# Channel attention: PE sums the exponentials of five of eight heads in PSUM, flip and projection share a bank

### Which function is being tuned?

```python
def _L3_attn_ref(x, w_qkv, b_qkv, w_proj, b_proj):
    B, L, C = x.shape            # 4, 3136, 128
    H, hd, scale = 8, C // 8, C ** (-0.5)
    q, k, v = jnp.split(x @ w_qkv + b_qkv, 3, axis=-1)
    q, k, v = (to_heads(q), to_heads(k), to_heads(v))      # (B, H, L, hd)
    attn = (q * scale)[..., :, None] * k[..., None, :]     # (B, H, L, 16, 16)
    attn = jax.nn.softmax(attn, axis=-1)
    out = jnp.einsum('bhlij,bhlj->bhli', attn, v)
    out = out.transpose(0, 2, 1, 3).reshape(B, L, C)
    return out @ w_proj + b_proj
```

### Which lines change?

`BY_PE` is 5 * 16 = 80 of the 128 rows of a token's scores. PE sums the exponentials of these rows in 16 matmuls with the identity, one for each of the 16 elements, which accumulate in a PSUM bank `ps_s`. VectorE reduces the other 48 rows and all 128 weighted ones, and takes the reciprocal in two parts, one from PSUM. To have a bank for the sums, flip and projection share the bank `ps_o`; the projection moves in PE's turn ahead of the sums, and the addition to the tokens moves in VectorE's turn ahead of the reduction.

```diff
+    BY_PE = 5 * HD
-        terms = sb("terms", [BT, EVERY, 2, P, HD])
-        sums = sb("sums", [BT, 2, 2, P])
+        terms = sb("terms", [BT, EVERY, 2 * P, HD])
+        sums = sb("sums", [BT, 2, 2 * P])
-        ps_t = ps("ps_t", [P, 512])
-        ps_p = ps("ps_p", [P, 512])
+        ps_s = ps("ps_s", [P, 512])
+        ps_o = ps("ps_o", [P, 512])
+        ps_t, ps_p = ps_o[:, 0:P], ps_o[:, 2 * P:3 * P]
+        pe_sums = ps_s[0:BT, 0:BY_PE]
 # PE, after the projection of q, k, v and ahead of the lowering
+                    k, rk = j - 5, (r + 3) % EVERY
+                    if live(k):
+                        wait(pe, copied, k + 1)
+                        pe.matmul(ps_p[:, 0:BT], w["proj"][:, :], turned[:, rk % 2, :], start=True, stop=True).then_inc(out_ready, 1)
+                    k, rk = j - 2, (r + 2) % EVERY
+                    if live(k):
+                        wait(pe, grown, 2 * k + 2)
+                        wait(pe, inverted, k)
+                        for n in range(HD):
+                            m = pe.matmul(pe_sums, w["ident"][0:BT, 0:BT], terms[:, rk, 0:BY_PE, n],
+                                          start=(n == 0), stop=(n == HD - 1))
+                        m.then_inc(pe_reduced, 1)
 # PE, after the lowering
                     k, rk = j - 4, r
                     if live(k):
                         wait(pe, normed, k + 1)
-                        wait(pe, copied, k)
+                        wait(pe, added, k)
                         pe.transpose(ps_t[:, 0:BT], head_out[:, rk % 2, :], w["ident"][0:BT, 0:BT]).then_inc(flipped, 1)
-                    k, rk = j - 5, (r + 3) % EVERY
-                    if live(k):
-                        wait(pe, copied, k + 1)
-                        wait(pe, added, k)
-                        pe.matmul(ps_p[:, 0:BT], w["proj"][:, :], turned[:, rk % 2, :], start=True, stop=True).then_inc(out_ready, 1)
 # ScalarE, ahead of the exponentials
                         wait(act, reduced, k - 3)
+                        wait(act, pe_reduced, k - 3)
 # VectorE, after the score of block j
-                    k, rk = j - 2, (r + 2) % EVERY
-                    if live(k):
-                        wait(dve, weighted, k + 1)
-                        wait(dve, normed, k - 1)
-                        dve.tensor_reduce(sums[:, rk % 2, :, :], terms[:, rk, :, :, :], AX_X, ALU.add).then_inc(reduced, 1)
-                        wait(dve, reduced, k + 1)
-                        dve.reciprocal(inv[:, rk % 2, :], sums[:, rk % 2, 0, :]).then_inc(inverted, 1)
                     k, rk = j - 5, (r + 3) % EVERY
                     if live(k):
                         wait(dve, out_ready, k + 1)
                         ...
+                    k, rk = j - 2, (r + 2) % EVERY
+                    if live(k):
+                        wait(dve, weighted, k + 1)
+                        wait(dve, normed, k - 1)
+                        dve.tensor_reduce(sums[:, rk % 2, BY_PE:2 * P], terms[:, rk, BY_PE:2 * P, :], AX_X, ALU.add).then_inc(reduced, 1)
+                        wait(dve, pe_reduced, k + 1)
+                        dve.reciprocal(inv[:, rk % 2, 0:BY_PE], pe_sums)
+                        wait(dve, reduced, k + 1)
+                        dve.reciprocal(inv[:, rk % 2, BY_PE:P], sums[:, rk % 2, BY_PE:P]).then_inc(inverted, 1)
```

More of the change, by code:

```diff
@@ L1416, in channel_attention_stage @@
         reduced, inverted, normed = sem("reduced"), sem("inverted"), sem("normed")
+        pe_reduced = sem("pe_reduced")
         flipped, copied, out_ready, added = sem("flipped"), sem("copied"), sem("out_ready"), sem("added")
@@ L1490, in body @@
                         wait(act, reduced, k - 3)
+                        wait(act, pe_reduced, k - 3)
                         for s in range(2):
                             wait(act, lowered, 2 * k + 1 + s)
-                            act.activation(terms[:, rk, 0, s * P // 2:(s + 1) * P // 2, :].rearrange("p i j -> p (i j)"),
+                            act.activation(terms[:, rk, s * P // 2:(s + 1) * P // 2, :].rearrange("p i j -> p (i j)"),
                                            half_score(s), ACT.Exp, scale=float(P) ** -0.5).then_inc(grown, 1)
@@ L1566, in body @@
                         wait(pool, grown, 2 * k + 2)
-                        pool.tensor_tensor(terms[:, rk, 1, :, :].rearrange("p (h i) j -> p h i j", h=HEADS),
-                                           terms[:, rk, 0, :, :].rearrange("p (h i) j -> p h i j", h=HEADS),
+                        pool.tensor_tensor(terms[:, rk, P:2 * P, :].rearrange("p (h i) j -> p h i j", h=HEADS),
+                                           terms[:, rk, 0:P, :].rearrange("p (h i) j -> p h i j", h=HEADS),
                                            heads(qkv[:, rk, 2 * P:3 * P]).unsqueeze(2).broadcast_to([BT, HEADS, HD, HD]),
@@ L1574, in body @@
                         wait(pool, flipped, k - 1)
-                        pool.tensor_tensor(head_out[:, rk % 2, :], sums[:, rk % 2, 1, :], inv[:, rk % 2, :], ALU.mult).then_inc(normed, 1)
+                        pool.tensor_tensor(head_out[:, rk % 2, :], sums[:, rk % 2, P:2 * P], inv[:, rk % 2, :], ALU.mult).then_inc(normed, 1)
                 each(pool, body)
```

### Where does the old version spend its time?

How to read it: one execution, slowest core, us unless ns; L and a number is a source line. 1 busy time by engine, 2 the same in 40 slices (tenths; PEclk the granted TensorE clock), 3 DMA queues, 4 the chain that set the end, 5 groups by cost and what they waited for, 6 DMA issues and landing times. The chain is left out here.

```text
span 11214.2 us, 118046 instructions
## 1 busy us (share of the span) xinstructions
PE 9028.3 (81%) x33048; PEld 5123.8 (46%) x33048; DVE 8118.7 (72%) x8629; ACT 5089.7 (45%) x9595; POOL 6138.4 (55%) x3720
## 2 busy tenths in 40 slices
PE   6888878888778888788887899898979786777777
PEld 3333333333333333333333899746454543443434
DVE  7999979999889999699997211162727273876967
ACT  4555536555455555355553010254545441333344
POOL 5999949999769999499996000101010001442523
PEclk9999989999989999899998999898989897667677
DMA  3333323333233333133333000364545544000000
GB/s 112 112 101 113 118 77 105 118 111 101 90 118 101 108 120 107 75 120 114 101 110 111 0 0 0 123 187 136 160 156 146 174 122 138 3 12 15 0 15 6
DMA packets 315744, 1046.49 MB, mean 93 GB/s; under 512 B 36709, under 2 KB 52397, under 8 KB 309942
## 3 DMA queue, kind: packets, MB, share of 16 engines
q1 hardware_dynamic: 315290, 1041.42, 29.9%
HBM read 835.63 MB, written 205.65 MB: 93 GB/s over the span
## 5 line engine op out<-in xcount | busy, mean ns | idle before, releaser
L835 POOL TENSOR_TENSOR sc_g<-sc_h,sc_cs 128x784 f32<-128x784 f32 x2048 | 3749.0, 1853 | 250.0 <-DVE sc_h L796 127.6
L624 PE MATMUL sc_ps_y<-sc_g,ident 128*128 128x392 f32 x8192 | 3113.3, 517 | 106.5 <-DVE y L769 98.6
L796 DVE TENSOR_TENSOR_SCAN sc_h<-sc_a,sc_state,sc_slot 128x784 f32<-128x784 f32 x1216 | 2245.8, 1847 | 52.0 <-ACT sc_a L700 8.8
L624 PEld LDWEIGHTS sc_ps_y<-sc_g,ident 128*128 128x128 f32 x8192 | 1539.9, 199 | 1240.1 <-issue 261.9
L828 POOL TENSOR_TENSOR sc_dbu<-sc_du,sc_bs 128x784 f32<-128x784 f32 x832 | 1542.6, 1854 | 99.1 <-DVE sc_du L759 99.1
L796 DVE TENSOR_TENSOR_SCAN sc_h<-sc_slot,sc_state,sc_dbu 128x784 f32<-128x784 f32 x832 | 1523.9, 1832 | 49.2 <-POOL sc_dbu L828 31.5
L615 PE MATMUL sc_slot<-sc_stk,w_sel 96*128 96x512 bf16 (+1 forms) x2432 | 617.1, 335 | 968.1 <-DVE sc_h L796 967.9
L700 ACT ACTIVATE sc_slot<-sc_delta,w_A 128x784 f32<-128x784 f32 x832 | 763.3, 917 | 1388.9 <-DVE sc_h L796 1387.4
L777 DVE TENSOR_TENSOR sc_slot<-sc_du,sc_slot 128x784 f32<-128x784 f32 x1216 | 1169.3, 962 | 150.6 <-PE sc_slot L615 149.6
L700 ACT ACTIVATE sc_a<-sc_delta,w_A 128x784 f32<-128x784 f32 x1216 | 1132.9, 937 | 12.1 <-DVE sc_h L796 9.8
L615 PEld LDWEIGHTS sc_slot<-sc_stk,w_sel 96*128 96x128 bf16 x2432 | 168.1, 97 | 1646.0 <-DVE sc_h L796 1441.4
(11 more groups left out here) (305 smaller groups left out, 13401.7 us busy)
## 6 DMA issues: line engine op xcount, KB each, us to landing
sc_cs<-scan_rows SPq DMA_DIRECT2D x1024, 392.0 KB, 3.8
sc_bs<-scan_rows SPq DMA_DIRECT2D x448, 392.0 KB, 4.8
similarities<-ra_grown SPq DMA_DIRECT2D x112, 784.0 KB, 4.7
rb_prob<-similarities SPq DMA_DIRECT2D x112, 784.0 KB, 5.4
similarities<-ra_grown SPq DMA_DIRECT2D x112, 588.0 KB, 5.0
rb_prob<-similarities SPq DMA_DIRECT2D x112, 588.0 KB, 5.0
ex_up<-in_w SPq DMA_DIRECT2D x16, 1024.0 KB, 9.6
ex_down<-in_w SPq DMA_DIRECT2D x16, 1024.0 KB, 7.5
```

Of the source, the lines that this page charges most:

```text
L624: m = pe.matmul(ps_y[:, j, 0:HCH], w["ident"][:, :], g[:, i % GR, j * HCH:(j + 1) * HCH], start=(n == 0), stop=(n == NST - 1))
L796: dve.tensor_tensor_scan(h[:, i % HR, order], decays[:, order], inputs[:, order], state[:, k, s:s + 1], ALU.mult, ALU.add).then_inc(h_read ...
L835: pool.tensor_tensor(g[:, i % GR, :], h[:, i % HR, :], cs[:, n, :], ALU.mult).then_inc(g_ready, 1)
```

### How fast was the old version?

| what | before |
|---|---|
| median of three runs | 11208.55 us (11203.28 to 11214.08) |
| profiled execution, its own time | 11215.84 us |
| its span | 11214.2 us |
| busy PE / VectorE / ScalarE / GpSimd | 81% / 72% / 45% / 55% |
| VectorE's reduction, L1540 | 493.8 us in 112 instructions |
| PE's lowering, L1461 | 406.3 us in 896 instructions |
| GpSimd's weighting, L1567 | 506.2 us in 112 instructions |

### Faster or slower?

New time over old: 1.0731, so slower.

The changed kernel takes 12024.98 us (median of four runs, 12018.73 to 12061.3) against 11209.4 us before (median of four): a ratio of 1.0731, 95% interval 1.0711 to 1.0752, or 816 us more. The profiled execution took 12061.3 us, its span is 12059.9 us.

The account below looks back on a forecast made before the run. VectorE bounded the kernel before; the change would close a 16.1 us loop through PE's sums, 7.5 us more for each of 112 blocks. That 840 us, less perhaps 80, gave 11,960 us, range 11,580 to 12,120.

Parts of the forecast that it names:

- The loop: Channel attention: sums, lowering, exponential, score, addition, reduction, reciprocals and handovers follow one another with nothing hidden, 16.1 us a turn.
- one tie: PE's sums of block j-2 wait until VectorE has inverted block j-3, because their bank is single; no size given separately.
- The sums: PE's 16 fp32 matmuls of 80 columns, 32 passes at about 0.17 us each, 5.6 us in the loop.
- The 40 ns: Start time added to each 80-column pass of PE's sums, on top of 1.6 ns a column.
- the 80 us taken off: Stretches at the upper level and the ends of each image were to take perhaps 80 us off the 840.
- the loop's loss: At PE's mostly low clock, 7.5 us more for each of 112 blocks, 840 us.
- The lower end: If PE's clock rose to full, sums and lowering would halve: loop 11.4 us, loss 310 us; range from 11,580 us.
- One reading: In the kernel before, PE's lowering matmuls and the exponentials were said to run under VectorE's 4.41 us reduction.
- The other side: PE's sums find room beside VectorE's work, saving 1.3 us per block, 145 us in all: 11,060 us; chance of faster 0.03.

### Why was the prediction right, and which step of it failed?

**Main cause.** PE's sums stand with all their length in a closed loop: sums, lowering (the subtraction of each row's bound), exponential, the next score, and back over VectorE's turn to the next sums. VectorE, the engine that was to be relieved, waits 875.7 us in it. With 15 of the 16 matmuls left out, the sums are 5.6 us shorter and the turn 5.7 us (16.19 to 10.48), and the kernel took 11401 us: some 620 of the 816 us are the length of the sums in this loop, and 193 us stay without it, with the flip (the transpose of the result) still waiting 2.71 us for the addition in the bank that it shares. It is the place that puts them there: with the lowering moved ahead of the sums, and everything else of the change kept, the time fell from 12025 to 11188 us (ratio to the kernel before 0.9981, 0.9967 to 0.9996).

That last run changed two things at once. It opened the loop, and it left PE without a gap, at a granted clock of 1.00 in place of 0.55. No run separates the two. An estimate from the rows: in a turn of 16.27 us at the lower clock PE had 13.57 us of work, so at that clock an open loop could win at most 2.7 us a turn, 300 of the 837 us, and the kernel would still be some 550 us slower than before. By this estimate the larger part came with the clock, which was full only in the run in which PE had no gap.

**The loop was forecast term by term, and it came.** The prediction closed the loop through VectorE's inversion of the sums and put the turn at 16.1 us in place of 8.64; the trace has 16.29 by starts in the turn read, median 16.19. The time, 12025 us, lies 65 us over the forecast of 11960.

**The step that failed: one tie where there were two.** The prediction named one wait that closes the loop: the sums wait for the inversion, "because the bank is single". There was a second of nearly equal length. The bank that flip and projection share makes the flip wait for the addition, which follows the score; the projections of q, k, v and of the output follow the flip, and the sums follow them. With the sums' bank freed 3.4 us earlier in VectorE's turn the kernel still took 11964 us; with the shared bank freed early it took 12005 us; with both, 11594 us. The changed wait of the flip (from `copied` to `added`) has no place in the prediction. Its sum did not suffer: the tie that it did name holds the turn at 16.03 us by itself, as the run with the shared bank freed early shows. That the second was no longer, the two paths ending within 0.2 us of each other, was luck.

The Trainium skill, PSUM — Partial Sum Buffer, section "PSUM bank collisions raise a hardware error", has the rule behind that wait: guard PSUM with semaphores by bank (more finely, by bank and quadrant), not by address. In this trace the wait is 2.71 us of PE's idle time at the flip in the turn read; its price is less, as with the flip freed PE idled 4.13 us ahead of the sums and only 20 us were won. The Trainium skill, Perfetto Trace Analysis, section "Matmuls", advises that independent groups rotate through different banks, so that emptying one overlaps the next group. No run here gave the sums a second bank; reading their single bank out earlier was worth 61 us, as long as the other bank held PE.

**The mis-sized terms.** The sums were put at 0.17 us a pass and 5.6 us; they take 0.186 us a pass and 5.96 us from start to start, some 40 us over 112 blocks. The 40 ns added in that term for the start of a pass came from no row. Of the 80 us taken off for stretches at the upper clock and the ends of the images, 24 came: 840 us was the loop's loss, 816 was measured. The lower end, a full clock with sums halved, was wrong in its size too: where PE did run at the full clock, with the lowering first, a block's sums took 4.41 us from start to start against 5.96, not half, while the eight wide matmuls of the lowering fell from 3.73 to 1.96 us. One reading was loose: of the kernel before it says that the exponentials run under the reduction, but the second one, at 9608.82 us, ran almost wholly beside the reciprocal that follows; the sum does not use this.

**The other side.** The forecast's best case had the sums finding room beside VectorE's work for a gain of 145 us. In the order as changed they find none: even with 15 of the 16 matmuls left out the kernel took 11401 us. With the lowering first they do find room, but the gain is 23 us, 0.2%, since PE, busy without a gap, then sets the turn at 8.12 us.

### What carries over to other kernels?

Before handing work to an engine with free time, write down the loop that its place in that engine's order closes: what it waits for, and what now stands behind it. Here the change cost 816 us with the 16 matmuls ahead of the lowering and gained 23 us with them behind it, where they also filled PE's gaps and its clock was full. Where two waits end together, taking one away shows little (61 and 20 us) and taking both shows 431, so a small effect of one experiment does not clear its suspect.

### What did the runs show of the hardware?

Of eight kernels, the only one in which PE never stopped from 9550 to 9650 us was the only one with a granted clock of 1.00 there, that is 2.4 GHz: the one with the lowering first, with a median turn of 8.12 us in each of the four images. The changed kernel had PE busy 83.09 us of 100 at a granted clock of 0.55, and the kernel before 83.06 at 0.55; with both banks freed early it was 92.09 at 0.69. Below that the busy time does not order the clock: with the shared bank alone freed early it was 73.04 at 0.65. Leaving 15 of the 16 matmuls out of the kernel with the lowering first brought a gap back (2.39 us in the turn read), the clock down to 0.52 and the time up by 147 us: less work made it slower. The Trainium skill, TensorE: Matmul & The Clock Gate, "Part 1: The HAM clock gate", says that the throttled clock is the default and activity releases it; the run without a gap, at 1.00, agrees.

A narrow fp32 pass follows the clock only in part. A pass of 80 columns with its own weight load goes at 186 ns at the lower clock (5.96 us for 32) and 138 ns at the full one (4.41 us for 32), where the lowering's 512 columns go from 3.73 to 1.96 us for eight. At the full clock the weight loads of a block's sums were busy without a break beside them, 4.53 us for 32, so the loads, not the columns, are the likelier limit there; that was not tested by itself.

```profile
9576.88 4.53 PEld L1479 LDWEIGHTS ca_ps_s<-ca_terms,ident 112*112 112x112 f32 x32
```
